# ScalarE's exponential placed ahead of the slope of the new scores, in the last of four graph layers

**Trace summary.** How to read it: one execution, slowest core, us unless ns; L and a number is a source line. 1 busy time by engine, 2 the same in 40 slices (tenths; PEclk the granted TensorE clock), 3 DMA queues, 4 the chain that set the end, 5 groups by cost and what they waited for, 6 DMA issues and landing times.

```text
span 699.1 us, 17607 instructions
## 1 busy us (share of the span) xinstructions
PE 629.2 (90%) x5948; PEld 461.5 (66%) x5994; DVE 569.5 (81%) x2442; ACT 524.4 (75%) x823; POOL 513.1 (73%) x542
## 2 busy tenths in 40 slices
PE   3999799999779999999999999879999998999972
PEld 2888677777456666676666666657676676766652
DVE  5799759999578888888888888679888888788862
ACT  2554389999558777777777776668999989899882
POOL 6377628999595567777777766758887788777884
PEclk9999899999779999999999999999999999999997
DMA  9900000000200000000000000000000001000011
GB/s 254 288 10 1 1 1 1 2 1 0 91 1 1 1 3 2 1 2 1 2 1 2 2 2 1 3 3 4 7 29 19 19 18 30 22 17 19 19 32 46
DMA packets 31302, 16.80 MB, mean 24 GB/s; under 512 B 3558, under 2 KB 30444, under 8 KB 31212
## 3 DMA queue, kind: packets, MB, share of 16 engines
q1 hardware_dynamic: 27744, 14.46, 7.8%
q10 hardware_dynamic: 3468, 1.20, 0.8%
HBM read 9.59 MB, written 4.19 MB: 20 GB/s over the span
## 4 chain that ended last, share of the span: by engine, by line
PE 53%; DVE 17%; SPq 10%; issue 5%; POOL 5%; ACT 4%; DMA 4%; DVEq 1%; ACTq 0%; POOLq 0%
PE pair L1121 17%; SPq L532 10%; PE pair L1312 5%; PE quad L1261 4%; DMA mask<-eT 4%; DVE arena L1026 3%; PE quad L1174 3%; PE pair L1277 2%; PE pair L1283 2%; PE pair L1193 2%; PE quad L1164 2%; PE pair L1291 2%; DVE bn L580 2%; PE quad L1185 2%; PE pair L1185 2%
## 5 line engine op out<-in xcount | busy, mean ns | idle before, releaser
L669 POOL TENSOR_TENSOR arena<-arena,nmx 128x1024 f32<-128x1024 f32 x64 | 121.3, 1895 | 68.3 <-DVE nmx L1052 68.3
L1121 PE MATMUL pair<-identf,arena 128*128 128x128 f32 x880 | 122.7, 281 | 0.0
L555 POOL TENSOR_SCALAR X<-yb,ln 128x128 f32<-128x128 f32 x256 | 113.7, 456 | 5.1
L1121 PEld LDWEIGHTS pair<-identf,arena 128*128 128x128 f32 x880 | 95.1, 142 | 25.8 <-issue 25.8
L691 POOL TENSOR_TENSOR arena<-arena,nmx 128x1024 f32<-128x1024 f32 x38 | 72.1, 1897 | 32.2 <-DVE nmx L1026 32.1
L548 POOL TENSOR_TENSOR ln<-ln,neghalf 128x4 f32<-128x4 f32 x64 | 66.9, 1046 | 32.9 <-DVE ln L589 32.7
L817 ACT ACTIVATE arena<-quad 128x1024 f32<-128x1024 f32 x64 | 65.9, 1030 | 27.7 <-PE quad L1215 17.7
L1043 DVE TENSOR_TENSOR arena<-quad,mask 128x1024 f32<-128x1024 f32 x64 | 77.8, 1215 | 3.6 <-PE quad L1261 3.0
L1052 DVE TENSOR_REDUCE nmx<-arena 128x8 f32<-128x1024 f32 x64 | 78.1, 1220 | 1.8
L867 ACT ACTIVATE arena<-arena 128x1024 f32<-128x1024 f32 x64 | 68.1, 1064 | 1.1 <-POOL arena L669 1.1
L580 DVE BATCH_NORM_STATS2 bn<-yb 128x6 f32<-128x128 f32 x256 | 58.3, 279 | 11.5 <-POOL yb L698 9.6
(11 more groups left out here) (200 smaller groups left out, 1498.3 us busy)
## 6 DMA issues: line engine op xcount, KB each, us to landing
X<-in_x SPq DMA_DIRECT2D x16, 256.0 KB, 5.5
arena<-in_adj SPq DMA_DIRECT2D x16, 256.0 KB, 5.5
out<-X SPq DMA_DIRECT2D x16, 256.0 KB, 2.3
mask<-eT SPq DMA_DIRECT2D x128, 2.2 KB
mask<-sel SPq DMA_DIRECT2D x6, 256.0 KB
nat_all<-in_L_gnn_W ACTq DMA_DIRECT2D x2, 64.0 KB, 5.3
w<-in_L_gnn_W ACTq DMA_DIRECT2D x2, 64.0 KB, 6.1
nat_all<-in_L_gnn_W_loop ACTq DMA_DIRECT2D x1, 64.0 KB, 3.0
```

The costliest lines, as they stand in the source:

```text
L555: last = nc.gpsimd.tensor_scalar(x_of(b)[:, cols(g)], y_of(L, b)[:, cols(g)], ln[s][:, g:g + 1], ln[s][:, G + g:G + g + 1], ALU.add, ALU.mult)
L669: nc.gpsimd.tensor_tensor(v3(P2[t % 3], HEADS), v3(P2[t % 3], HEADS), nmx2[t % 2][:].unsqueeze(2).broadcast_to([128, HEADS, N]), ALU.add)\
L1121: last = nc.tensor.transpose(dst[:, cols(i)], src[:, cols(i)], identf[:])
```

**Starting point.**

| what | value |
|---|---|
| time, median of 3 runs | 698.7 us (698.46 to 699.27) |
| profiled execution: time, span | 700.79 us, 699.1 us |
| granted TensorE clock, mean | 0.974 of full speed |
| busy: TensorE, VectorE, ScalarE, GpSimd | 90%, 81%, 75%, 73% |
| slope L817 | 64 instructions, 1030 ns each |
| copy L884 | 64 instructions, 1015 ns each |
| `eT` copies L1013 of two batches in a row start at | 601.12 and 615.49 us, 14.37 apart |
| `eT` copy to the end of its 8 DMA issues | 601.12 to about 607.5 us |

**Computes.**

```python
def _L3_gnn_ref(h, adj_mask, W, a):      # h [64,128,128], adj_mask [64,128,128]
    b, n, _ = h.shape
    Wh = (h @ W).reshape(b, n, H, HD).transpose(0, 2, 1, 3)      # H = 8, HD = 16
    e1 = jnp.einsum('bhnd,d->bhn', Wh, a[:HD])
    e2 = jnp.einsum('bhnd,d->bhn', Wh, a[HD:])
    e = e1[:, :, :, None] + e2[:, :, None, :]
    e = jnp.where(adj_mask[:, None] == 0, -jnp.inf, e)
    e = jnp.where(e >= 0, e, 0.2 * e)
    attn = jax.nn.softmax(e, axis=-1)
    h_prime = jnp.einsum('bhij,bhjd->bhid', attn, Wh)
    return h_prime.transpose(0, 2, 1, 3).reshape(b, n, D_OUT)
# ... three layers of other kinds come before ...
x = _layernorm(x + _L3_gnn_ref(x, adj, L3_gnn_W, L3_gnn_a), axis=-1)
```

**Patch.** The exponential of graph t - 3 moves within ScalarE's step t from the last place to the place ahead of the slope. No instruction is added or removed, and no wait or buffer is changed. L884 and the `xT` copy stay ahead of both.

```diff
                 if t == 4:
                     values_out(1)
+                if graph(t - 3):
+                    act.wait_ge(sem("L3_less_max"), t - 2)
+                    p = rows_of(t - 3)
+                    nc.scalar.activation(p, p, ACT.Exp).then_inc(sem("L3_exp"), 1)
                 if t >= EARLY:
                     slope(t)
                 if graph(g):
                     act.wait_ge(sem("L3_pv_mm"), g + 1)
                     need(act, sem("L3_out_mm"), g - 1)
                     nc.scalar.copy(oT[g % 2][:], bank[7][:, 0:2 * N]).then_inc(sem("L3_oT"), 1)
-                if graph(t - 3):
-                    act.wait_ge(sem("L3_less_max"), t - 2)
-                    p = rows_of(t - 3)
-                    nc.scalar.activation(p, p, ACT.Exp).then_inc(sem("L3_exp"), 1)
```

**Forecast.** The prediction took a loop through DMA issues, TensorE, VectorE and the eT copy to set layer 3's batch: 13 x 0.45 = 5.9 us, less about 1 us at the end and something for late DMAs, gave 702.8 us, range 698.2 to 706.5.

**Outcome.** Change in run time: +0.94%.

The changed kernel takes 705.67 us (median of 4 runs, 704.08 to 709.7) against 698.71 us before: 6.96 us more, ratio 1.0094 with a 95% interval of 1.0062 to 1.0125. It is slower, by 4.3 to 8.7 us.

What follows compares the result with a forecast made beforehand.

Steps and rivals of the forecast that it cites:

- What delays oT delays the loop.: Second step of a layer 3 batch: no slack, since TensorE transposes oT right after its copy and VectorE idles for it.
- The delay in the second step: Slope, oT copy and division come about 0.45 us later per batch; slope at 609.9 instead of 609.46.
- VectorE's chain and the DMAs follow one for one.: After the late oT, VectorE's work and the transfers shift equally, so the 0.45 us delay returns each batch.
- In the other three steps ScalarE has room and the shift is absorbed.: Batch steps other than the second: the exponential's new place was to add no time there.
- A loop sets it: 8 DMA issues: Layer 3's 14.37 us batch: issues, last landing, second graph's scores, TensorE products and transposes, VectorE work, eT copy, next issues.
- The deductions: Taken off 5.9 us for 13 batches: about 1 us at the end, and something for batches with late DMA landings.
- about 1 us for the end: End of layer 3, without slopes: L884 no longer stands behind an exponential, saving about 1 us.
- The deduction for late transfers: Layer 3 batches whose DMA lands late: an amount the prediction called only "something" was taken off.
- The rival way: Earlier transposes let ScalarE finish the exponential before the DMA lands; only the end's gain remains, 697.8 us; no separate chance given.

**Why the prediction was right in direction and range, and short in size.**

The main cause: with the exponential ahead of the slope, ScalarE does the copy of the 8 transposes, the xT copy where there is one, the exponential, the slope and the oT copy in one row, and TensorE stands at the back transpose of oT until the row is over. Before, the exponential ran behind the oT copy, while TensorE did the back transpose, the next projections and the next scores. A closed ring of ScalarE and TensorE over four steps now takes 14.91 us where a batch took 14.37, and most of the batches of layer 3 are as long as that ring. The number that shows it: with the oT copy moved ahead of the slope and the exponential left first, the kernel takes 698.77 us, the time before, instead of 705.67.

- **"What delays oT delays the loop."** Right, though the loop is another one than was forecast (below). With the exponential between slope and oT copy, the slope starts as soon as its scores are there, and the kernel takes 740.08 us.
- **The delay in the second step, forecast as 0.45 us.** It was added up from the end of the 8 transposes: L884 0.89, the xT copy 0.54 and the exponential 0.96 make 2.39 us to the slope. That is what was measured, 608.85 to 611.24. Against its scores the slope is 0.57 us late, and the batch is 0.54 us longer, a little more than forecast.
- **"VectorE's chain and the DMAs follow one for one."** This step failed. They are delayed too, but they do not set the batch any more. With half of the transfers left out, which shortens their path by 3 us (four issues of 0.74), the changed kernel's batch stays at 14.91 us and its time at 705.15 us.
- **"In the other three steps ScalarE has room and the shift is absorbed."** This failed as well. In the fourth step the slope starts at 603.28, 0.34 us after its scores, and the back transpose at 604.62 follows oT directly; this wait is the other ScalarE stretch of the ring. The new order in the other three steps alone gave 703.33 us, though that variant also puts two exponentials around one L884 and so says nothing of the share.
- **"A loop sets it: 8 DMA issues", with no ScalarE line among the leading ones of the chain of waits.** Half true. The kernel before ran two rings of almost equal length: with half of the transfers left out its batch still took 14.36 us, on TensorE and ScalarE. The chain of waits shows one of them only. So taking time off one ring alone gave the ordinary batch nothing: not the missing transfers, and not the order exponential, oT copy, slope, which takes the exponential from ahead of L884 and left the batch at 14.37 us with the transfers' issues leading the chain.
- **The deductions.** About 1 us for the end was oversized, it gave 0.2. The deduction for late transfers was real, and too small: one batch of before took 15.50 us, 0.4 of it by a longer gap between two issues and 0.7 by a late landing, while the changed kernel waited 0.92 us for its own transfers in the same stretch (594 to 596 us) and kept to 14.91. Other batches of before took up to 14.6, and the last of the 13 took only 14.43 in the changed kernel. So the 13 batches grew by 5.0 us and not by 13 x 0.54 = 7.0.
- **The total.** 702.8 was forecast, 4.1 us more; 6.96 were measured, with an interval of 4.3 to 8.7, and the profiles give 5.2 for layer 3. The mis-sized terms are the 0.45 that measured 0.54 (1.2 us more over 13 batches), the end's 1 us that measured 0.2 (0.8 more), and the uneven batches, for which 0.8 us was taken off where they took off 2.0; 0.4 us came ahead of graph 9 and stood in no term. That leads from 4.1 to the profiles' 5.2, within rounding. The 1.8 us between these and the median's 7.0 lie within the interval; the four runs of the changed kernel alone spread from 704.08 to 709.7 us, and nothing here explains them further. That the total came out inside the range is in part luck: the loop that was to carry the delay is not the one that carried it, and nothing in the forecast tied the 0.45 to the ring that did.
- **The rival way** (the exponential is over before the transfer lands, and the loop is untouched) did not come about: in the changed kernel the last transfer had landed by 609.84, when the weight load that waited for it started, and the exponential ran from 610.28 to 611.35.

TensorE could not fill the wait with the projections and scores behind it, though they were ready: in the changed kernel the 8 projections start at 612.86, right behind the back transpose of 612.59. By the Trainium skill, TensorE: Matmul & The Clock Gate, "Step-by-step: what each phase is for", TensorE's matmuls stay in program order and only weight loads are pulled ahead; the trace agrees.

Another reason that could be thought of, dearer exponentials next to copies and slopes by reloads of ScalarE's tables, is excluded: both traces have two ACT_TABLE_LOAD of 1.28 us each, at 4 us and at about 90 us, and none in layer 3, and the 64 exponentials take 68.57 us together before and 68.56 after. By the Trainium skill, ScalarE: Activation LUTs, "Table sets: the hidden batching unit", cheap functions such as relu and copy are in every table set, so their order beside the exponential asks for no reload; the trace agrees, with those counts and durations.

**What to carry to other kernels.**

In an engine's list, put first what another engine waits for next, and the work with a long lead where nothing urgent stands behind it. Here the exponential is not needed until TensorE transposes its rows a step later (it ends at 611.35 in the changed kernel, they are transposed from 615.20). It cost nothing behind the oT copy (698.71 us), nor at the head of the step with the oT copy next (698.77 us). The small oT copy is what matters, though it is a third as long. And ask for each instruction moved "what stands behind it in this list, and who waits for that", since the delayed one that costs need not be the one it was moved past. Before trusting a chain of waits, look for a second ring of nearly the same length: a ring that is 0.01 us shorter does not show, and leaves almost nothing of a gain on the first: 3 us taken off the transfers' path shortened the ordinary batch by 0.01 us, and the whole kernel by 2.5 us, mostly where late transfers no longer lengthened a batch.

**What was not expected of the hardware.**

The chip did what the rows say; the surprise was the structure. Five orders of the same ScalarE instructions within a step gave 698.77, 703.33, 705.67, 712.17 and 740.08 us. And 3 us of transfer issues per batch taken off the path that the chain of waits showed brought 0.01 us per ordinary batch.

In one batch, the stretch of 586 to 596 us, the transfers came late in both kernels: before, the gap behind the first issue was 0.42 us instead of 0.04 and the last landing took 2.43 us instead of 1.73; after, TensorE waited 0.92 us. With half of the transfers this batch of the kernel before took 14.36 us. What held them up isn't known from these traces.
